# A binarized residual block on eight cores: the first convolution's box-sum term moves from TensorE products to a DMA broadcast with a VectorE scalar, and its border terms to GpSimd sums

## The chip, the cores and the metric

One Trainium2 chip, eight cores, one launch. Every core runs the same program on its own data. The metric is the device time of the slowest core in microseconds (us).

## The reference

```python
def binary_activation(x, alpha, beta):     # forward value: alpha * (sign((x - beta) / alpha) + beta)
def binarize_weight(w):                    # per output channel: sign((w - mean) / alpha_w) * alpha_w + mean
def conv3x3(x, w):                         # stride 1, padding 1, NCHW
def batchnorm(x, gamma, beta):             # mean and variance over batch, height, width, eps 1e-5
def maxout(x, pos, neg):                   # pos * relu(x) - neg * relu(-x)

a1 = binary_activation(x, alpha_a1, beta_a1)
out = maxout(batchnorm(conv3x3(a1, binarize_weight(w1)), g1, b1) + x, pos1, neg1)
x1 = out
a2 = binary_activation(out, alpha_a2, beta_a2)
out = maxout(batchnorm(conv3x3(a2, binarize_weight(w2)), g2, b2) + x1, pos2, neg2)
```

`x` is (32, 256, 28, 28) in float32, the weights are (256, 256, 3, 3).

The binarized weight is `sign * alpha_w + mean`, and `alpha_w` cancels in the normalization up to eps. So the convolution is a convolution of signs with signs (whole numbers), plus a term that is the same for all output channels up to a factor: `mean / alpha_w` times the sum of the input signs over all channels and the 3x3 window (the **box sum**), plus, where `beta` isn't 0, a sum of taps that differs at the image's border (the **mask** or border term).

## The kernel before, in words

**Split.** Each core computes the whole first convolution (all 256 output channels, since batch statistics and the second convolution need all), and then only 32 output channels of the second. Channels lie on partitions in two halves of 128. Images are taken in quads (`QUAD` = 4), since four images times 32 own channels fill the partitions in the second convolution.

**First phase, loop over n = 0 to 31.** The queues are written out by hand, one program per engine, tied by semaphores.
- SP loads image k into one of three slots of `xs` (`load_x`), once `q_ready` says that image k-3 has been read.
- ScalarE makes signs into `q` (`signs(n + 4)`, L638).
- TensorE computes three groups of 12 matmuls (`products(n, i)`, L496), each into a PSUM pair `prod[:, i]`. Both halves of the output channels are packed into one number: half 1 times 2046 plus half 0.
- ScalarE takes out the upper number (`upper`, L670), VectorE the lower one (`lower`, L896), which frees the PSUM pair. VectorE adds the groups in int16 (`add_group`, L904) into `conv[:, n]`.
- Once a quad TensorE sums the signs over channels (`channel_sums`, L449), ScalarE copies them to `sums` (L682), and GpSimd makes the 3x3 box sums from it in five instructions (`box_sums`, L1137 to L1148) into `box[:, g]`, fp16. Two images of a quad share one 32-row block of it, with the masks added in their own rows by `right_sums`.
- **Statistics**, three images behind (`LAG`). TensorE spreads box sum and border term over the 128 output channels with a matmul of `place` and `box` into the PSUM pair `term` (`stat_spread`, L462). VectorE adds it to `conv` with a sum over the image (`statistics`, L911, into `z`), and ScalarE squares `z` with a sum (`square`, L675). `halves_of(n)` gives the two half images for step n.
- `place` is made early in the loop. VectorE computes the values per channel (`position_values`), splits them into three bfloat16 parts and writes them into a matrix `D` (`rows`, at n = 1); TensorE turns it (`turn_rows(0)`) and ScalarE copies it (`copy_place(0)`). GpSimd does the same for the second convolution (`rows2`, at g = 1), turned at the end of the phase (`turn_rows(1)`, `copy_place(1)`).

On VectorE the order in step n is: statistic, `lower(n, 0)`, `add_group(n-1, 2)`, `lower(n, 1)`, statistic, `add_group(n, 1)`, `lower(n, 2)`.

**Between the phases.** Six half images of statistics are left after the last group. Then `norm_coefficients` makes mean, variance and scale, `rows` writes a second matrix with the scale in it, TensorE turns it, ScalarE copies it to `place`, and the first `normalize` (L941) starts the second phase.

**Second phase.** Per image: spread into PSUM (L462), `normalize` (L941), addition of x by GpSimd or TensorE, signs on ScalarE and VectorE, and per quad the second convolution; then its statistics and the last, elementwise phase. The change doesn't touch it.

## Time and profile before

| | |
|---|---|
| median of 3 runs | 456.02 us (454.65 to 456.07) |
| profiled execution, its time | 455.13 us |
| its span on the slowest core (core 0) | 453.3 us |
| spans of the other cores | 449.8 to 450.9 us |
| first group of the first convolution starts | 24.78 us |
| first `normalize` of the second phase starts | 271.62 us |
| busy: TensorE, VectorE, ScalarE, GpSimd | 371.0, 411.7, 341.4, 183.1 us |
| granted TensorE clock, mean of core 0 | 0.938 of full speed |

The profile is one execution, read on the slowest core; the span goes from the first to the last instruction, and the execution's time is 1.8 us longer. All times in the rows are counted from the span's start. "Busy" is the sum over the instructions of an engine with overlaps counted once. An instruction's duration is a little longer than its pitch in a row of like instructions, since the next one starts before the last one has drained.

### The profile page before, as it was taken

Reading aid. Unit: us, or ns where it says so; the run is one execution under the profiler, and the core shown is the slowest. Engines: PE = TensorE matmul, PEld = TensorE weight load, DVE = VectorE, ACT = ScalarE, POOL = GpSimd, SP = SyncE. Lnnn points to the kernel's source line nnn. Section 1 sums busy time; section 2 is a strip of 40 time slices with the busy share of each in tenths; the row PEclk is TensorE's granted clock in tenths of the full one; section 3 lists DMA queues with packets and bytes.
Section 4 is the critical chain, followed back from the end, with each engine's and each line's share of the span. In section 5 each row is a group of like instructions: output and inputs, shape, how many; then the busy total and the mean of one; then the engine's idle time right before and its main releaser. Section 6 shows DMA issues by size and latency. Waiting matters only on the chain.

```text
span 453.3 us, 7897 instructions; the slowest of 8 cores (449.8 to 453.3 us)
## 1 busy us (share of the span) xinstructions
PE 371.0 (82%) x3025; PEld 182.7 (40%) x3025; DVE 411.7 (91%) x624; ACT 341.4 (75%) x430; POOL 183.1 (40%) x159
## 2 busy tenths in 40 slices
PE   0189699999999999999999647786979777695962
PEld 0055354555555555555555212233433333233531
DVE  6679998989989898998989976899899999999886
ACT  1888778788888787887866548888879778797155
POOL 7002105440040400304022007579979798797222
PEclk9999899999999999999999855699998999999987
DMA  8957242423424324322060006785865757641006
GB/s 208 338 179 257 71 144 72 143 79 135 143 74 140 119 95 143 107 107 73 3 211 1 0 1 176 232 238 157 230 205 161 219 172 205 185 147 28 3 35 248
DMA packets 18277, 62.19 MB, mean 137 GB/s; under 512 B 2624, under 2 KB 3008, under 8 KB 18112
## 3 DMA queue, kind: packets, MB, share of 16 engines
q1 hardware_dynamic: 17664, 61.45, 43.5%
q8 instruction: 24, 0.39, 0.4%
q10 hardware_dynamic: 576, 0.24, 0.3%
q14 instruction: 13, 0.11, 0.1%
HBM read 55.26 MB, written 3.21 MB: 129 GB/s over the span
## 4 chain that ended last, share of the span: by engine, by line
PE 48%; DVE 22%; POOL 16%; issue 8%; ACT 4%; DMA 1%; DVEq 0%; POOLq 0%
PE prod L496 37%; POOL late L1156 5%; DVE late L941 4%; PE term L462 3%; DVE conv L957 3%; PE prod L511 3%; POOL late L1160 3%; DVE q L947 2%; POOL hor L1144 2%; ACT conv L643 2%; POOL vert L1137 2%; POOL box L1148 2%; PE prod L539 2%; DVE late L911 1%; DVE late L896 1%
## 5 line engine op out<-in xcount | busy, mean ns | idle before, releaser
L496 PE MATMUL prod<-q,w1t 128*128 128x392 f16 (+3 forms) x1152 | 204.4, 331 | 0.9 <-ACT w1t L724 0.6
L496 PEld LDWEIGHTS prod<-q,w1t 128*128 128x128 f16 x1152 | 107.5, 98 | 85.1 <-issue 14.3
L1137 POOL TENSOR_TENSOR vert<-sums 128x420 f16<-128x420 f16 x15 | 18.1, 1204 | 179.2 <-ACT sums L682 179.2
L702 ACT ACTIVATE q<-late,small 128x784 f16<-128x784 f32 x64 | 66.2, 1034 | 26.7 <-DVE q L947 21.0
L1156 POOL TENSOR_TENSOR late<-late,xs 128x784 f32<-128x784 f32 x32 | 61.1, 1911 | 43.8 <-DVE late L941 42.4
L670 ACT ACTIVATE late<-prod 128x784 int16<-128x784 f32 x64 | 52.7, 824 | 28.1 <-PE prod L496 28.1
L941 DVE SCALAR_TENSOR_TENSOR late<-conv,small,prod 128x784 f32<-128x784 int16 x64 | 64.4, 1020 | 8.7 <-PE prod L462 8.7
L904 DVE TENSOR_TENSOR conv<-conv,late 128x1568 int16<-128x1568 int16 x64 | 66.6, 1041 | 0.1
L911 DVE SCALAR_TENSOR_TENSOR late<-conv,term 128x784 f32<-128x784 int16 x60 | 57.9, 965 | 9.5 <-PE term L462 7.9
L704 ACT ACTIVATE w1t<-late,small 128x784 f16<-128x784 f32 x64 | 65.7, 1027 | 0.0
L896 DVE SCALAR_TENSOR_TENSOR late<-late,prod 128x784 int16<-128x784 int16 x64 | 61.7, 965 | 3.6 <-ACT late L670 3.6
L675 ACT ACTIVATE late<-late 128x784 f32<-128x784 f32 x64 | 54.4, 850 | 3.6 <-DVE late L911 3.6
L638 ACT ACTIVATE q<-xs,small 128x1568 f16<-128x1568 f32 x32 | 54.0, 1687 | 0.0
L511 PE MATMUL prod<-xs,c 128*128 128x392 f32 x96 | 47.0, 622 | 5.7 <-DVE late L941 5.4
L947 DVE TENSOR_TENSOR q<-q,w1t 128x1568 f16<-128x1568 f16 x32 | 43.1, 1346 | 0.4 <-ACT w1t L704 0.4
L539 PE MATMUL prod<-q,w2t 128*32 128x378 f16 (+3 forms) x792 | 39.7, 340 | 3.2 <-DVE conv L962 3.2
L670 ACT ACTIVATE conv<-prod 128x784 int16<-128x784 f32 x32 | 26.4, 824 | 16.2 <-PE prod L496 16.2
L462 PE MATMUL prod<-box,place 64*128 64x392 f16 x136 | 24.3, 369 | 12.7 <-DVE late L941 11.2
L896 DVE SCALAR_TENSOR_TENSOR conv<-conv,prod 128x784 int16<-128x784 int16 x32 | 30.9, 965 | 0.5 <-ACT conv L670 0.4
L511 PEld LDWEIGHTS prod<-xs,c 128*128 128x128 f32 x96 | 19.5, 226 | 23.2 <-DVE late L941 12.3
L539 PEld LDWEIGHTS prod<-q,w2t 128*32 128x32 f16 x792 | 19.7, 99 | 17.9 <-issue 6.1
L462 PE MATMUL term<-box,place 64*128 64x392 f16 x120 | 20.6, 339 | 3.7 <-DVE late L911 3.7
(166 smaller groups left out, 375.4 us busy)
## 6 DMA issues: line engine op xcount, KB each, us to landing
xs<-x SPq DMA_DIRECT2D x32, 784.0 KB, 4.5
xs<-x SPq DMA_DIRECT2D x64, 392.0 KB, 4.3
conv<-late SPq DMA_DIRECT2D x32, 98.0 KB, 3.9
out<-conv SPq DMA_DIRECT2D x8, 392.0 KB, 2.6
conv<-w SPq DMA_DIRECT2D x6, 384.0 KB, 8.1
conv<-w SPq DMA_DIRECT2D x1, 1152.0 KB, 16.7
c<-const ACTq DMA_DIRECT2D x1, 128.0 KB, 9.4
masks<-rows SPq DMA_DIRECT2D x1, 98.0 KB, 16.2
```

Of the source, the lines that this page charges most:

```text
L462: last = nc.tensor.matmul(bank[:, r, 0:TILE], place[part, n % QUAD, o, :], box[part, n // QUAD, :], start=start, stop=True)
L496: last = nc.tensor.matmul(prod[:, i, r, 0:TILE].rearrange(rc, c=SIDE)[:, part[0], part[1]], w1c[:, GROUP_CHUNKS * i + c, :], window(n, h, ...
L511: nc.tensor.matmul(prod[:, 1, r, 0:TILE], ident32, xs[:, m % X_SLOTS, 1, TILE * r:TILE * r + TILE], start=True, stop=False)
L539: last = nc.tensor.matmul(z2_bank(g, r)[OWN * j:OWN * j + OWN, 0:TILE].rearrange(rc, c=SIDE)[:, part[0], part[1]], w2t[:, h, tap, :], wind ...
L670: nc.scalar.activation(to.rearrange("p (r c) -> p r c", r=2), prod[:, i, :, 0:TILE], ACT.Copy, scale=1.0 / PACK).then_inc(upper_ready, 1)
L702: nc.scalar.activation(inner(m)[:, o, :, :], late[:, slot, o, :].rearrange(rc, c=SIDE), ACT.Sign, bias=bias_sign[:, o:o + 1], scale=scale_ ...
L704: last = nc.scalar.activation(other_sign[:, m % 2, o * PIX:(o + 1) * PIX], late[:, slot, o, :], ACT.Sign, bias=bias_sign[:, o:o + 1], scal ...
L896: stt(to.rearrange("p (r c) -> p r c", r=2), up.rearrange("p (r c) -> p r c", r=2), -PACK, prod[:, i, :, 0:TILE], ALU.mult, ALU.add).then_ ...
L904: tt(whole, whole, hl[:, n % 2, i - 1, :, :].rearrange("p o f -> p (o f)"), ALU.add).then_inc(ready, 1)
L911: stt(z[:, o, :].rearrange("p (r c) -> p r c", r=2), conv[:, n, o, :].rearrange("p (r c) -> p r c", r=2), 1.0, bank[:, :, 0:TILE], ALU.mul ...
L941: stt(late[:, slot, o, :].rearrange("p (r c) -> p r c", r=2), conv[:, m, o, :].rearrange("p (r c) -> p r c", r=2), scale[:, o:o + 1], prod ...
L1156: tt(late[:, slot, 0, :], late[:, slot, 0, :], xs[:, m % X_SLOTS, 0, :], ALU.add).then_inc(x_added, 1)
```

## The change

The statistics no longer use the masks. The box sum alone is a plane of whole numbers per image, the same for all channels: GpSimd makes it in float32, casts it to int16 (`total`), and DMAs on SP's queue read the row of each image and half image from its one partition and write it to all 128 (`spread_total` into `wide`, in place of what was the fourth slot of `late`, unused in this phase). `statistics` then computes `wide * boxval + conv`, with `boxval` a scalar per partition. `place` and its matrix aren't made in the first phase.

The border term's share in mean and variance is put in afterwards by formula. It needs, per channel, sums of the border lines, border columns and corners of `conv` and of the box sums: GpSimd accumulates these over the images (`add_edges`, `add_box_edges`) and works out constants once (`edge_values`). VectorE multiplies them in `edge_products`, ahead of the last statistic.

`halves_of` starts one step later, with three half images in steps 4 and 5. The channel sums go to the start of a quad's first image (quad 0: behind the first group of image 1), in the bank `term[:, 0]`. `turn_rows(1)` and `copy_place(1)` go from the end of the phase to image 12.

```diff
         def halves_of(n):
-            return range(2 * (n - LAG), 2 * (n - LAG) + 2) if n >= LAG else range(0)
+            if n <= LAG:
+                return range(0)
+            if n <= LAG + 2:
+                return range(3 * (n - LAG - 1), 3 * (n - LAG))
+            return range(2 * (n - LAG), 2 * (n - LAG) + 2)
...
+            def spread_total(m):
+                g, j = m // QUAD, m % QUAD
+                sp.wait_ge(total_done, g + 1)
+                if g:
+                    sp.wait_ge(stat_used, 2 * (m - QUAD) + 2)
+                    sp.wait_ge(edge_box_added, m - QUAD + 1)
+                for r in range(2):
+                    row = total_row(j, r)
+                    sp.dma_start(wide[:, j, TILE * r:TILE * r + TILE],
+                                 total[row:row + 1, :].rearrange("a (b f) -> a b f", b=1).to_broadcast([1, 128, TILE])).then_inc(wide_loaded[j], 16)
             for k in range(X_SLOTS, IMAGES):
                 sp.wait_ge(q_ready, k - X_SLOTS + 1)
                 load_x(k)
+                if k >= 2 * QUAD and k % QUAD == 0:
+                    for j in range(QUAD - 1):
+                        spread_total(k - 2 * QUAD + j)
+                if k >= 2 * QUAD and k % QUAD == 1:
+                    spread_total(k - 2 * QUAD - 1 + QUAD - 1)
+            for m in range(IMAGES - 2 * QUAD, IMAGES - QUAD):
+                spread_total(m)
...
                 for i in range(GROUPS):
                     products(n, i)
-                    for k in halves_of(n)[i:i + 1]:
-                        stat_spread(k // 2, k % 2)
-                    if i == 0 and n == 2:
+                    if i == 0 and n == 1:
                         channel_sums(0, 0)
...
-            def statistics(n, o, bank=term):
-                dve.wait_ge(stat_term, 2 * n + o + 1)
+            def statistics(n, o):
+                dve.wait_ge(wide_loaded[n % QUAD], 32 * (n // QUAD + 1))
                 dve.wait_ge(conv_ready, n + 1)
                 if n:
                     dve.wait_ge(squared, 2 * n + o - 1)
-                stt(z[:, o, :].rearrange("p (r c) -> p r c", r=2), conv[:, n, o, :].rearrange("p (r c) -> p r c", r=2), 1.0,
-                    bank[:, :, 0:TILE], ALU.mult, ALU.add, accum_out=zsum[:, o, n:n + 1]).then_inc(stat_used, 1)
+                stt(z[:, o, :], wide[:, n % QUAD, :], boxval[:, o:o + 1], conv[:, n, o, :], ALU.mult, ALU.add,
+                    accum_out=zsum[:, o, n:n + 1]).then_inc(stat_used, 1)
+            def edge_products():
+                count = IMAGES * PIX
+                dve.wait_ge(edge_ready, 1)
+                nc.vector.tensor_reduce(edge_z[:, :, 0:4].rearrange("p o (k a) -> p o k a", k=2), edge[:, :, :, :, :],
+                                        axis=AX.X, op=ALU.add)
+                link(copy(edge_z[:, :, 4:8].rearrange("p o (a b) -> p o a b", a=2), edge[:, :, 0, :, 0:SIDE:SIDE - 1]))
+                link(tt(edge_kz, edge_z, edge_k, ALU.mult))
+                link(nc.vector.tensor_reduce(edge_sum, edge_kz, axis=AX.X, op=ALU.add))
+                link(stt(edge_var, edge_sum, -2.0 / count, edge_var, ALU.mult, ALU.add))
...
-                if n == 1:
-                    rows(boxval, tapval, D_of[0])
...
+                if k < QUADS:
+                    tt(total_wide[:, :, :], hor[:, :, :], right_sums, ALU.add).then_inc(total_added, 1)
+                    pool.wait_ge(total_added, k + 1)
+                    for j in range(QUAD):
+                        if k:
+                            pool.wait_ge(wide_loaded[j], 32 * k)
+                    copy(total[:, :].rearrange(rc, c=SIDE), total_wide[:, :, :]).then_inc(total_done, 1)
+            def edge_values():
+                pool.wait_ge(values1_ready, 1)
...
+            def add_box_edges(n):
+                pool.wait_ge(wide_loaded[n % QUAD], 32 * (n // QUAD + 1))
+                plane = wide[:, n % QUAD, :].rearrange(rc, c=SIDE)
+                copy(edge_scaled[:, 0, :, :], plane[:, ends, :])
+                link(copy(edge_scaled[:, 1, :, :], plane[:, :, ends].rearrange("p r c -> p c r")))
+                tt(edge_box[:, :, :, :], edge_box[:, :, :, :], edge_scaled[:, :, :, :], ALU.add).then_inc(edge_box_added, 1)
+                pool.wait_ge(edge_box_added, n + 1)
+            def add_edges(n):
+                pool.wait_ge(conv_ready, n + 1)
+                plane = conv[:, n, :, :].rearrange("p o (r c) -> p o r c", c=SIDE)
+                copy(edge_new[:, :, 0, :, :], plane[:, :, ends, :])
+                link(copy(edge_new[:, :, 1, :, :], plane[:, :, :, ends].rearrange("p o r c -> p o c r")))
+                tt(edge[:, :, :, :, :], edge[:, :, :, :, :], edge_new[:, :, :, :, :], ALU.add).then_inc(edge_added, 1)
+                pool.wait_ge(edge_added, n + 1)
             for g in range(QUADS):
+                if g:
+                    for j in range(QUAD):
+                        add_box_edges(QUAD * (g - 1) + j)
                 box_sums(g)
+                if g == 0:
+                    edge_values()
                 if g == 1:
                     rows2()
+                if g:
+                    for j in range(QUAD):
+                        add_edges(QUAD * (g - 1) + j)
+            for n in range(IMAGES - QUAD, IMAGES):
+                add_box_edges(n)
+            for o in range(HALVES):
+                link(ts(edge_scaled[:, :, :, :], edge_box[:, :, :, :], boxval[:, o:o + 1], None, ALU.mult))
+                link(tt(edge[:, o, :, :, :], edge[:, o, :, :, :], edge_scaled[:, :, :, :], ALU.add))
+            for n in range(IMAGES - QUAD, IMAGES):
+                add_edges(n)
+            copy(edge_sum, edge_mean).then_inc(edge_ready, 1)
```

## Rows read from the trace of the kernel before

**Rows 1.** Windows, one quad: length, busy us per engine, granted clock, DMA share, GB/s:

```profile
128.10:155.80 27.70, 27.70 (x179) 14.41 (x178) 25.98 (x37) 23.18 (x34) 5.01 (x6) 1.00 0.35 117
```

**Rows 2.** The chain that ended last, over one quad: start us, us, engine, tile, line:

```profile
122.53 0.92 PE prod L449 x16
...
128.14 4.06 PE prod L496 x24
132.47 2.06 PE prod L496 x12
...
150.21 0.92 PE prod L449 x16
```

**Rows 3.** Timeline of VectorE, image period in steady state: start us, us, instruction:

```profile
154.43 0.97 DVE L896 SCALAR_TENSOR_TENSOR conv<-conv,prod 128x784 int16<-128x784 int16 x1
155.31 1.64 DVE L904 TENSOR_TENSOR conv<-conv,late 128x1568 int16<-128x1568 int16 x1
156.88 0.96 DVE L896 SCALAR_TENSOR_TENSOR late<-late,prod 128x784 int16<-128x784 int16 x1
```

**Rows 4.** Timeline of GpSimd in that stretch:

```profile
155.26 0.86 POOL L1145 TENSOR_TENSOR sums<-vert,masks 128x392 f16<-128x392 f16 x1
```

**Rows 5.** Line L911 on VectorE: count, shortest/median/longest in ns:

```profile
L911 DVE SCALAR_TENSOR_TENSOR late<-conv,term x60: 956/965/972, 55.6 to 261.5; 128x784 f32<-128x784 int16 x60
```

**Rows 6.** Timeline of GpSimd, the first box sums:

```profile
42.83 0.93 POOL L1137 TENSOR_TENSOR vert<-sums 128x420 f16<-128x420 f16 x1 [33.95 <-ACT sums L682]
43.84 0.89 POOL L1139 TENSOR_TENSOR vert<-vert,sums 128x420 f16<-128x420 f16 x1
...
46.54 0.95 POOL L1148 TENSOR_TENSOR box<-hor,sums 128x392 f16<-128x392 f16 x1
```

**Rows 7.** Timeline of GpSimd, start of `rows2`:

```profile
78.25 0.31 POOL L313 CAST boxpart<-small 128x1 bf16<-128x1 f32 x2 [5.02 <-issue]
...
79.19 0.31 POOL L313 CAST boxpart<-small 128x1 bf16<-128x1 f32 x2
```

**Rows 8.** GpSimd lines: count, shortest/median/longest in ns:

```profile
L317 POOL TENSOR_TENSOR small<-small,tappart x2: 208/620/1033, 78.9 to 79.8; 128x9 f32<-128x9 f32 x2
```

**Rows 9.** The same for the horizontal box sum:

```profile
L1144 POOL TENSOR_TENSOR hor<-vert x15: 838/841/1577, 44.8 to 418.7; 128x392 f16<-128x392 f16 x15
```

**Rows 10.** The same for the addition of the input:

```profile
L1156 POOL TENSOR_TENSOR late<-late,xs x32: 1840/1857/2695, 272.8 to 414.2; 128x784 f32<-128x784 f32 x32
```

**Rows 11.** The same for the last phase's line:

```profile
L1183 POOL TENSOR_SCALAR conv<-conv,prm,small x3: 992/1600/3442, 437.4 to 444.3; 128x784 f32<-128x784 f32 x3
```

**Rows 12.** Timeline of VectorE around GpSimd's longest L1183:

```profile
440.65 1.02 DVE L1100 SCALAR_TENSOR_TENSOR conv<-conv,small 128x784 f32<-128x784 f32 x1
...
442.54 1.02 DVE L1100 SCALAR_TENSOR_TENSOR conv<-conv,small 128x784 f32<-128x784 f32 x1
```

**Rows 13.** Timeline of VectorE, start of the first phase:

```profile
42.39 0.23 DVE L313 CAST boxpart<-small 128x2 bf16<-128x2 f32 x2
...
47.95 0.66 DVE L873 COPY late<-boxpart 128x12 bf16<-128x12 bf16 x8
```

**Rows 14.** Timeline of VectorE, images 5 and 6:

```profile
78.07 0.97 DVE L911 SCALAR_TENSOR_TENSOR late<-conv,term 128x784 f32<-128x784 int16 x1
...
79.85 0.97 DVE L904 TENSOR_TENSOR conv<-conv,late 128x1568 int16<-128x1568 int16 x1
```

**Rows 15.** Timeline of ScalarE, image 1:

```profile
38.03 0.84 ACT L670 ACTIVATE late<-prod 128x784 int16<-128x784 f32 x1
```

**Rows 16.** Timeline of VectorE, last statistic and first normalization:

```profile
262.43 0.97 DVE L911 SCALAR_TENSOR_TENSOR late<-conv,prod 128x784 f32<-128x784 int16 x1
...
271.62 2.91 DVE L941 SCALAR_TENSOR_TENSOR late<-conv,small,prod 128x784 f32<-128x784 int16 x3 [1.36 <-PE prod L462]
```

**Rows 17.** DMA by line: size, median us to landing:

```profile
conv<-late SPq DMA_DIRECT2D x32, 98.0 KB, 3.9
```

**Rows 18.** Landing of L366, one transfer per image:

```profile
DMA to landing us min/median/max: 2.1/3.9/6.5
```

More of the change, by code:

```diff
@@ L114, in binary_resnet_block @@
         tappart = sb("tappart", [128, HALVES, PARTS, TAPS], bf16)
-        small = sb("small", [128, 200], fp32)
+        small = sb("small", [128, 340], fp32)
+        total = sb("total", [128, TILE], i16)
+        total_wide = sb("total_wide", [128, ROWS, SIDE], fp32)
+        edge = sb("edge", [128, HALVES, 2, 2, SIDE], fp32)
+        edge_box = sb("edge_box", [128, 2, 2, SIDE], fp32)
+        edge_scaled = sb("edge_scaled", [128, 2, 2, SIDE], fp32)
+        edge_new = sb("edge_new", [128, HALVES, 2, 2, SIDE], fp32)
         tap_upper = sb("tap_upper", [128, TAPS], i16)
@@ L164, in binary_resnet_block @@
         t = [col(2) for _ in range(4)]
-        root, unused = col(2), col(2)
+        root, unused, idle = col(2), col(2), col(2)
+        edge_k, edge_z, edge_kz = (col(16).rearrange("p (o k) -> p o k", o=2) for _ in range(3))
+        edge_sum, edge_mean, edge_twice, edge_var, edge_square, whole_tap, center, mean_in, spread_in = (
+            col(2) for _ in range(9))
+        edge_corner, edge_corner2, edge_line2 = (col(8).rearrange("p (o a b) -> p o a b", o=2, a=2) for _ in range(3))
+        edge_pair, edge_pair2 = (col(4).rearrange("p (o a) -> p o a", o=2) for _ in range(2))
+        tap_rows = col(6).rearrange("p (o a) -> p o a", o=2)
         prod = ctx.enter_context(nc.psum_tensor("prod", [128, GROUPS, 2, 512], fp32))
@@ L278, in binary_resnet_block @@
         box_ready = sem("box_ready")
-        stat_term = sem("stat_term")
+        total_added = sem("total_added")
+        total_done = sem("total_done")
+        wide_loaded = [sem(f"wide_loaded{j}") for j in range(QUAD)]
+        values1_ready = sem("values1_ready")
+        edges_cleared = sem("edges_cleared")
+        edge_box_added = sem("edge_box_added")
+        edge_added = sem("edge_added")
+        edge_ready = sem("edge_ready")
         stat_used = sem("stat_used")
@@ L350, in _ @@
                     load_half(m, o)
+            for m in range(IMAGES - QUAD, IMAGES):
+                spread_total(m)
             for m in range(IMAGES):
@@ L486, in products @@
                     pe.wait_ge(w1_ready, i + 1)
-                if i == 1 and chan_quad(n) is not None:
-                    pe.wait_ge(chan_copied, chan_quad(n) + 1)
                 if i == 1 and n == TURN2:
@@ L571, in _ @@
                     tap_sums()
-            first = halves_of(IMAGES)[0]
-            for k in range(first, 2 * IMAGES):
-                b = (k - first) % (GROUPS + 1)
-                if b and k - first <= GROUPS:
-                    pe.wait_ge(lower_ready, GROUPS * (IMAGES - 1) + b)
-                stat_spread(k // 2, k % 2, prod[:, b - 1, :, :] if b else term, max(first, k - GROUPS))
-            turn_rows(1)
             pe.wait_ge(c32_loaded, 16)
             finish_input(0)
+            pe.wait_ge(lower_ready, GROUPS * IMAGES)
             turn_rows(2)
@@ L681, in copy_channel_sums @@
                     act.wait_ge(box_ready, k)
-                nc.scalar.activation(sums[:, :], chan_bank(k)[:, 0:SUMS],
+                nc.scalar.activation(sums[:, :], term[:, 0, 0:SUMS],
                                      ACT.Copy).then_inc(chan_copied, 1)
@@ L713, in _ @@
             act.wait_ge(cleared, 1)
-            nc.scalar.activation(unused, D_flat[0][:, 0:2], ACT.Sqrt)
+            nc.scalar.activation(unused, idle, ACT.Sqrt)
             for o in range(HALVES):
@@ L1036, in _ @@
                 lower(n, 2)
+                for k in halves_of(n)[2:3]:
+                    statistics(k // 2, k % 2)
                 if n == 0:
@@ L1056, in _ @@
             add_group(IMAGES - 1, 2, conv_ready)
-            first = halves_of(IMAGES)[0]
-            for k in range(first, 2 * IMAGES):
-                b = (k - first) % (GROUPS + 1)
-                statistics(k // 2, k % 2, prod[:, b - 1, :, :] if b else term)
+            for k in range(halves_of(IMAGES)[0], 2 * IMAGES):
+                if k == 2 * IMAGES - 1:
+                    edge_products()
+                statistics(k // 2, k % 2)
             norm_coefficients()
             dve.wait_ge(cleared, 2)
-            dve.wait_ge(rows_ready, 2)
-            rows(fboxval, ftapval, D_of[1], early=True)
+            dve.wait_ge(rows_ready, 1)
+            rows(fboxval, ftapval, D)
             for m in range(IMAGES + 3 * QUAD):
```

142 lines of the change are left out of this document (87 added, 55 removed).

## Prediction

> **What bounds the kernel now.** I read the windows first, then the chain that ended last, then the timelines of the engines in one quad. In a quad of 27.70 us of the first phase TensorE is busy all the time, VectorE 25.98 us, ScalarE 23.18 us, GpSimd 5.01 us, and the DMA engines 0.35 of it [rows 1]. The chain is made of TensorE's products alone: from one quad's channel sums to the next are 150.21 - 122.53 = 27.68 us, 6.92 us an image [rows 2]. Two groups of twelve products run from 128.14 to 132.20; the next group starts at 132.47. The 0.27 us between is what one `stat_spread` costs, and there are two an image. TensorE without them needs (4.06 + 2.06) = 6.12 us an image and 0.92 us of channel sums a quad: 25.4 us. So the part to be removed does lie on the path. VectorE is close behind: seven instructions an image at a pitch of 0.88 us [rows 3], 6.2 us.
>
> The third thing to see is a wait. The two-input `add_group` (L904) that starts at 155.31 takes 1.64 us instead of 0.97, and GpSimd's box sum began at 155.26 and ended at 156.12 [rows 3, 4]. L911, whose second input is in PSUM, never takes over 0.972 us in 60 executions [rows 5]. The wait goes the other way too: L317 0.21 or 1.03 us, L1144 0.84 or 1.58 [rows 8, 9]. A two-input VectorE instruction on SBUF and a GpSimd instruction exclude each other; GpSimd, when it comes too late, loses 0.74 to 0.82 us. Where such VectorE instructions follow each other directly it loses all of them: L1183 takes 0.99 us alone and 3.44 us beside three in a row [rows 11, 12].
>
> **TensorE and the start.** Removed per image: two spreads, 0.54 us. In the first phase's start `rows` on VectorE goes, 42.39 to 48.61, 6.2 us [rows 13], when TensorE waits for it. ScalarE's long sign of the second weights stands behind it, so I take 4 us of the 6. Statistics now start at image 4 instead of 3, three an image for two images, so at image 6 (78.07 before, [rows 14]) as many are done. Image 6 could start at 74.
>
> **VectorE.** `statistics` keeps its 784 columns but takes a per-partition scalar (L941 has one and takes 1.02 instead of 0.965 us [rows 16, 5]: 2.91 for three, so a pitch near 0.94): 0.1 us an image, 6.3 in all. More matters that both inputs are now in SBUF: instead of two instructions an image that exclude GpSimd there are four, and two of them adjacent (the second statistic and `add_group(n, 1)`).
>
> **GpSimd, priced one by one.** Five instructions on 1 to 9 elements go from 78.25 to 79.19, 0.94 us or 0.19 each [rows 7] (the longest of them alone 0.21 [rows 8]); one that is waited for adds a gap of 0.08 us (42.83 + 0.93 to 43.84 [rows 6]). A two-input one costs (0.84 - 0.19)/392 = 1.7 ns per element in fp16 [rows 9] to (1.84 - 0.19)/784 = 2.1 in fp32 [rows 10]; a one-input one (0.99 - 0.19)/784 = 1.0 [rows 11].
> - Box sums as before: 42.83 to 47.49, 4.66 us. New `total_wide` 0.95 + 0.1, cast to `total` 0.19 + 0.40 + 0.08: 6.4 us a quad, 51 us for eight.
> - `edge_values`: its 32 instructions on 2 to 8 elements are all waited for, 0.27 each: 8.6 us. `rows2`, as now: 25 at 0.19: 4.8 us.
> - `add_box_edges`: copies of 56 elements twice (0.45 with one gap 0.53), addition of 112 (0.43 + 0.08): 1.0 us. `add_edges`: copies of 112 twice (0.59), addition of 224 (0.66 + 0.08): 1.35. Both 32 times: 75 us.
> - Scaling and the last copy: 2 us.
>
> Together 141 us, between 135 (fp16 rate, unlinked copies overlapping) and 145. I take 140. Before it was eight box sums and `rows2`, some 42 us.
>
> **What exclusion adds.** Per image from 4 to 31: the first statistic and `add_group(n-1, 2)` cost GpSimd 0.72 us each (a little under the three rows, as not every meeting is a full one), the adjacent pair 0.72 + 0.90: 3.06 us, 28 times: 86. Images 1 to 3 and the end add 6: 92 us. At the least, with 0.6 a meeting and an instruction let in between the pair, 75; at the most, at 0.82, 104.
>
> GpSimd starts earlier than now: channel sums 0 are copied behind ScalarE's second `upper` of image 1, which ends at 38.87 [rows 15]; box sums start at 39.6. So GpSimd ends at 39.6 + 140 + 92 = 271.6 us. Per quad it needs 6.4 + 4 x 2.35 = 15.8 of its own and 12.2 of waiting: 28.0 us, where TensorE would need 25.4 and VectorE, at 6.3 to 6.6 an image, 25 to 26.5. So GpSimd becomes the bound: up to `total_done` of the third quad it has 45 us of work and 25 of waiting, which makes 110 us and, with 2.1 for the transfer [rows 18], 112, while VectorE reaches image 11 at 74 + 5 x 6.4 = 106; and a statistic that waits stands in front of `lower`, which frees TensorE's banks. SP, which waits for `total_done` too, has `load_x` queued behind it, but that is three images ahead of its use.
>
> The rule of the Trainium skill, page "SBUF — State Buffer", section "Who interferes with whom", is the same: a Vector instruction with two SBUF inputs and a GpSimd instruction that reads SBUF exclude each other for the whole instruction. By it the 92 us are owed; without it GpSimd would end at 180 us and cost nothing. L904's 1.64 us agrees with it.
>
> **The end.** Before, from the last statistic (262.43) to the first normalization (271.62) are 9.2 us [rows 16]. Now `edge_ready` (271.6) comes first, then `edge_products`, five dependent small instructions, 1.1 us, then the last statistic and the 9.2, with 0.3 for more links in `norm_coefficients`: 282.2, 10.6 us later than now. Moving `turn_rows(1)` and `copy_place(1)` out of the end gives nothing: both lay beside the chain there. The second phase is unchanged.
>
> **Sum.** The profiled execution took 455.1 us (span 453.3); plus 10.6 is 465.7. It lies 0.9 under the median of 456.02, so 466.5; I say 466. Break-even is GpSimd ending at 261.0.
>
> **Rivals.**
> - **GpSimd keeps up (faster).** Place: GpSimd's queue. Its end must come before VectorE's last statistics. With 135 us of work and 75 of waiting it ends at 249.6 and binds nothing. Then 26 images from image 6 fall from 6.92 to between 6.35 (TensorE) and 6.6 (VectorE with its own waits for GpSimd): 8 to 15 us, with the start's 4, less 1.4 at the end: 11 to 17 us, 439 to 445. For it: small instructions hold VectorE up little in the trace (L904 at 79.85 stands beside `rows2` and takes its 0.97 [rows 14]). Against: 232 us are needed where 210 are there.
> - **The transfers bind.** 64 DMAs of 98 KB, each reading one partition's row 128 times, share SP's queue with `load_x`. The nearest row is L366, of the same 98 KB from 32 partitions: 3.9 us median, 2.1 at the least [rows 17, 18]. If eight a quad serialize at 3.9 behind loads that take 0.35 of 27.7 = 9.7 us, a quad lasts 41 us, 13 more, and seven quads give 92: some 545 us. At 2.1 it is 26.5 us a quad and hidden; `load_x` takes 4.5 us to land but is spread over 6.9 us without ever holding up a sign in the quad, and a statistic wants its plane only some 10 us after it is sent, so I expect them hidden.
> - **VectorE's waits alone.** GpSimd keeps up, but VectorE waits 0.6 us at each of its four excluded instructions whenever a long box sum is under way (as L904 does): 7 sums a quad, 4 to 5 meetings, 3 us, and less for the small ones: about 28 us a quad, the old time, with only the start won: 452 to 456.
>
> For the second one, the Trainium skill, page "SBUF — State Buffer", section "Door 1: The DMA port swizzle (why [64,N] ≈ [32,N])", gives 27.6 GB/s for four partitions. An estimate from that page is 100,352 B / 27.6 = 3.6 us a transfer and nearly the 545 us. No row here shows a single partition as source.
>
> **How the numbers follow.** GpSimd as the bound 0.52, GpSimd keeps up 0.27, VectorE's waits alone 0.10, transfers 0.11. The bound's own range is, with work and waiting at their ends, 455 to 484 us. The overall range 440 to 484 leaves out the transfers and the fastest few of the second case. Faster by over 0.3% (1.4 us, about what a measurement of this kernel can tell from no change): 0.27 and half of the 0.10: 0.32. Within: 0.06, from the other half and the lower edge of the first. Slower: 0.62.
>
> **What would show it.** GpSimd busy above 200 us in the first phase without idle stretches; L911 on VectorE with a longest value near 1.6 us; VectorE waiting in L911 for DMA or GpSimd from the third quad on; `edge_products` waiting for GpSimd. TensorE's gap of 0.27 us gone. Wrong it is if GpSimd idles before each quad's channel sums (it keeps up), if landing of the new transfers grows to tens of us (they bind), or if GpSimd isn't held up by the statistics.

## The result, and the profile after

The changed kernel takes 480.38 us (median of 4, 480.27 to 481.42), the kernel before 455.33 in the same session (453.59 to 456.07). The ratio is 1.056, 95% interval 1.052 to 1.060: slower by 25 us. The sign was forecast, and 480.4 lies in the range of 440 to 484, but the cost is more than twice the 10.6 us of the sum. The profiled execution has a span of 479.6 us on core 6. Where a run below has one execution in which the cores of one die worked at a lower granted clock and took longer (463.05, 462.5 and 469.83 us in the runs with no border sums, with PSUM, and with no border sums and all rows), its ratio leaves that execution out and its median counts it.

First the page's busy times, then one quad in the windows (columns as in [rows 1]).

```profile
PE 356.0 (74%) x2889; PEld 180.8 (38%) x2889; DVE 418.8 (87%) x604; ACT 337.9 (70%) x429; POOL 334.1 (70%) x406
```

```profile
229.46:258.56 29.10, 25.41 (x162) 13.90 (x160) 27.42 (x37) 18.78 (x32) 23.40 (x32) 1.00 0.69 111
```

This quad takes 29.1 us instead of 27.7 [rows 1] (29.1 to 30.7 in the five from 110.43 on, from one quad's first transfer to the next), and no engine fills it: TensorE works 25.4 us, VectorE 27.4, GpSimd 23.4. Only the DMA share stands out, 0.69 where it was 0.35. When no engine fills a period, the chain has to be read. Over that quad it is (start us, us, engine, tile, line):

```profile
228.08 1.36 POOL total L1188
229.44 0.02 issue
229.46 0.48 SPq L380
...
231.94 3.21 SPq L380
...
238.83 1.90 SPq L380
240.73 0.04 issue
240.77 7.17 DMA late<-total
...
248.07 0.69 POOL edge_scaled L1243
...
249.55 1.73 POOL vert L1172
...
257.18 1.36 POOL total L1188
258.54 0.02 issue
258.56 0.48 SPq L380
```

It is a loop through three parties. `total_done` releases SP, which issues seven transfers of the quad in 11.3 us (229.46 to 240.73); the eighth lands 7.2 us after its issue began. (In the quads before, one `load_x` stands between the sixth and the seventh.) Only then does GpSimd do the fourth `add_box_edges` (1.5 us), and only behind that in its queue the next box sums, 9.0 us to the next `total_done`: 11.3 + 7.2 + 1.6 + 9.0 = 29.1. In the chain of before [rows 2] there were only TensorE's products.

The groups by line show who waits for the transfers, and the list of DMA issues how long they take (median us to landing; for L380 the issuing instruction in ns, shortest, median, longest).

```profile
L1243 POOL CAST edge_scaled<-late 128x56 f32<-128x56 int16 x32 | 18.3, 571 | 37.6 <-DMA late<-total 36.8
L932 DVE SCALAR_TENSOR_TENSOR late<-late,small,conv 128x784 f32<-128x784 int16 x64 | 71.4, 1119 | 16.5 <-DMA late<-total 16.2 <-ACT late L696 0.3
L925 DVE TENSOR_TENSOR conv<-conv,late 128x1568 int16<-128x1568 int16 x64 | 71.4, 1115 | 0.2
```

```profile
L380 SPq DMA_DIRECT2D late<-total x64: 475/1622/3275, 44.7 to 269.6; - x64
```

GpSimd stands 36.8 us in front of `add_box_edges` for a landing, VectorE 16.2 us in front of statistics, six times, with `lower` behind them. The 64 transfers land after 6.9 us (5.3 to 9.0), where the sum had taken 2.1 from [rows 18]; `load_x` behind them in the queue now takes 8.9 us instead of 4.5.

The end of the first phase, on VectorE; it answers to [rows 16]:

```profile
277.68 1.03 DVE L932 SCALAR_TENSOR_TENSOR late<-late,small,conv 128x784 f32<-128x784 int16 x1 [0.16 <-ACT late L696]
...
287.18 0.39 DVE L939 TENSOR_REDUCE small<-edge 128x8 f32<-128x224 f32 x1 [8.46 <-POOL small L1293]
...
288.29 1.03 DVE L932 SCALAR_TENSOR_TENSOR late<-late,small,conv 128x784 f32<-128x784 int16 x1
...
297.68 1.97 DVE L976 SCALAR_TENSOR_TENSOR late<-conv,small,prod 128x784 f32<-128x784 int16 x2 [1.37 <-PE prod L507]
```

VectorE had been idle for 8.46 us when GpSimd's `edge_ready` came. From there to the first normalization are 10.6 us (287.1 to 297.7), as forecast (1.1 + 9.2 + 0.3). The second phase lasts 181.9 us from there, before it was 181.7. So the loss lies ahead of the first normalization, which comes 26.1 us later than before (271.6). VectorE itself comes late, since the loop holds up all engines: its last statistic but one starts at 277.7, before at 261.5. The other 9.9 us are lost at the end, where it stands idle for GpSimd, which ends at 287.1; the sum had 271.6 for that.

### The profile page after: what moved, and what is told of

The parts are those of the page before. It is cut to its first block, busy times and chain, and to the rows that moved or that the text cites. A ratio compares the mean times of both kernels' runs of the same rounds, so it can differ in the third digit from the quotient of the medians.

```text
span 479.6 us, 8005 instructions; the slowest of 8 cores (474.3 to 479.6 us)
## 1 busy us (share of the span) xinstructions
PE 356.0 (74%) x2889; PEld 180.8 (38%) x2889; DVE 418.8 (87%) x604; ACT 337.9 (70%) x429; POOL 334.1 (70%) x406
## 4 chain that ended last, share of the span: by engine, by line
POOL 31%; DVE 17%; SPq 16%; issue 11%; DMA 11%; PE 8%; ACT 4%; DVEq 0%; POOLq 0%; ACTq 0%
SPq L380 14%; DMA late<-total 8%; POOL late L1261 4%; DVE late L976 3%; POOL vert L1172 3%; POOL vert L1174 3%; DVE conv L992 3%; POOL hor L1179 3%; DVE q L982 3%; DMA xs<-x 3%; POOL sums L1180 3%; POOL late L1265 2%; PE prod L528 2%; PE prod L571 2%; PE prod L543 2%
## 5 line engine op out<-in xcount | busy, mean ns | idle before, releaser
L528 PE MATMUL prod<-q,w1t 128*128 128x392 f16 (+3 forms) x1152 | 203.3, 336 | 27.6 <-DVE late L917 15.4
L528 PEld LDWEIGHTS prod<-q,w1t 128*128 128x128 f16 x1152 | 111.7, 100 | 118.5 <-issue 24.8
L932 DVE SCALAR_TENSOR_TENSOR late<-late,small,conv 128x784 f32<-128x784 int16 x64 | 71.4, 1119 | 16.5 <-DMA late<-total 16.2
L925 DVE TENSOR_TENSOR conv<-conv,late 128x1568 int16<-128x1568 int16 x64 | 71.4, 1115 | 0.2
L543 PE MATMUL prod<-xs,c 128*128 128x392 f32 x96 | 44.5, 593 | 9.3 <-DVE late L976 4.3
L1243 POOL CAST edge_scaled<-late 128x56 f32<-128x56 int16 x32 | 18.3, 571 | 37.6 <-DMA late<-total 36.8
L507 PE MATMUL prod<-box,place 64*128 64x392 f16 x128 | 23.1, 364 | 10.7 <-DVE late L976 10.7
L1172 POOL TENSOR_TENSOR vert<-sums 128x420 f16<-128x420 f16 x15 | 20.2, 1346 | 12.9 <-ACT sums L703 12.4
L691 ACT ACTIVATE conv<-prod 128x784 int16<-128x784 f32 x32 | 25.9, 809 | 3.7 <-PE prod L528 3.7
L571 PEld LDWEIGHTS prod<-q,w2t 128*32 128x32 f16 x792 | 20.1, 100 | 18.1 <-issue 5.8
```

The source lines that it names most:

```text
L528: last = nc.tensor.matmul(prod[:, i, r, 0:TILE].rearrange(rc, c=SIDE)[:, part[0], part[1]], w1c[:, GROUP_CHUNKS * i + c, :], window(n, h, ...
L543: nc.tensor.matmul(prod[:, 1, r, 0:TILE], ident32, xs[:, m % X_SLOTS, 1, TILE * r:TILE * r + TILE], start=True, stop=False)
L571: last = nc.tensor.matmul(z2_bank(g, r)[OWN * j:OWN * j + OWN, 0:TILE].rearrange(rc, c=SIDE)[:, part[0], part[1]], w2t[:, h, tap, :], wind ...
L691: nc.scalar.activation(to.rearrange("p (r c) -> p r c", r=2), prod[:, i, :, 0:TILE], ACT.Copy, scale=1.0 / PACK).then_inc(upper_ready, 1)
L925: tt(whole, whole, hl[:, n % 2, i - 1, :, :].rearrange("p o f -> p (o f)"), ALU.add).then_inc(ready, 1)
L932: stt(z[:, o, :], wide[:, n % QUAD, :], boxval[:, o:o + 1], conv[:, n, o, :], ALU.mult, ALU.add, accum_out=zsum[:, o, n:n + 1]).then_inc(s ...
```

## The experiments

All edits are to the changed kernel, except in the last experiment. The times of before were 454.55, 454.15, 453.65 and 454.2 us (medians) in the four sessions. The table gives the median time, GpSimd's end (its clearing of `D`, which follows `edge_ready`), the first normalization and the median landing of L380's transfers.

| run | us | GpSimd's end | normalization | landing |
|---|---|---|---|---|
| before | 455.33 | | 271.6 | |
| changed kernel | 480.38 | 287.1 | 297.7 | 6.9 |
| all rows as source | 467.21 | 271.7 | 282.3 | 2.0 |
| box sums first | 470.92 | 275.6 | 286.2 | 6.9 |
| no border sums | 457.65 | | 272.0 | 6.8 |
| statistics from PSUM | 458.31 | 264.7 | 275.3 | 6.9 |
| no border sums, PSUM | 446.06 | | 264.6 | 6.8 |
| no border sums, all rows | 456.37 | | | |
| all rows, PSUM | 449.11 | 250.2 | 261.7 | 2.4 |
| both halves from one side | 569.04 | 375.1 | 385.7 | 12.2 |
| rows further apart | 475.54 | 281.7 | 292.4 | 6.3 |
| two sources, sums first | 469.50 | 274.7 | 285.4 | |

**1. The source of the transfers.** The same 98 KB are written, but read from all partitions of `total`. The lower and upper planes then hold other numbers, so the box term is wrong.

```
-    total[row:row + 1, :].rearrange("a (b f) -> a b f", b=1).to_broadcast([1, 128, TILE])
+    total[:, :]
```

> The change, but every one of the 64 transfers reads all 128 partitions of total (its own row each) instead of one row 128 times; bytes, packets, order and waits are the same, the statistics then see other planes. Theory A (the single source row is what makes them slow): landing falls from a median of 6.9 us to 3 to 4, GpSimd's 36.8 us of waiting for them to under 12, the time to 457 to 468 us. Theory B (128 packets of 784 bytes and the queue are slow wherever they read): landing stays at 6 to 7 us and the time at 478 to 482.

467.21 us (467.03 to 467.61), 1.028 of before [1.026, 1.030]: 13.2 us better for one edited source. One line of GpSimd and the normalizations on VectorE (shortest, median, longest ns; first and last start us):

```profile
late<-total SPq DMA_DIRECT2D x64, 98.0 KB, 2.0
```

```profile
271.66 0.52 POOL L1295 MEMSET w1t<- 128x512 f32 x1
```

```profile
L976 DVE SCALAR_TENSOR_TENSOR late<-conv,small,prod x64: 1014/1018/1032, 282.3 to 424.3; 128x784 f32<-128x784 int16 x64
```

These are the 271.6 and the 282.2 of the sum, and theory A holds (457 to 468 us; the landing is even shorter than its 3 to 4). With transfers at the price it had put in, the total of the forecast holds. Its picture of a quad holds only in part. From one quad's channel sums on TensorE to the next:

```profile
144.10:172.40 28.30, 25.38 (x161) 13.95 (x160) 28.30 (x37) 22.61 (x35) 26.55 (x36) 1.00 0.47 154
```

VectorE is busy for all 28.30 us, where 25 to 26.5 were forecast. GpSimd, which was to need 28.0 us a quad and be the bound, starts its box sums every 26.2 to 26.5 us in these quads: it is behind and catches up. It does end after VectorE, which waits 3.6 us for it at the end (8.5 in the changed kernel).

**2. The order on GpSimd.** A complete kernel: the box sums go ahead of the previous quad's `add_box_edges`, so that `total_done` doesn't wait for the landings.

```
+    total = sb("total", [128, 2, TILE], i16)       # total[:, k % 2, :]
                 box_sums(g)
+                if g:
+                    for j in range(QUAD):
+                        add_box_edges(QUAD * (g - 1) + j)
```

> Complete kernel. GpSimd makes the box sums of a quad before it adds the box edges of the last one, and total has two buffers, so the next total no longer waits for the last quad's transfers. Theory A (a loop of total, eight transfers, last box edges, box sums sets the quad's 29.1 us): the loop is cut, GpSimd's waits for transfers fall under 8 us, part of it comes back as exclusion, GpSimd ends near 262 to 270 instead of 287, time 455 to 464. Theory B (GpSimd's load is the bound and the waits only fill what exclusion would take): 472 to 480.

470.92 us (469.22 to 471.11), 1.035 [1.033, 1.037]. The landings take as long (6.9 us), but the loop of the chain is cut: GpSimd no longer waits for one, VectorE only 2.4 us. So the order alone wins 9.5 us, with transfers as slow as before. The time lies between my two expectations (455 to 464 and 472 to 480), and GpSimd ends at 275.6, not at 262 to 270. What holds the quad now is VectorE:

```profile
172.00:200.00 28.00, 25.51 (x165) 13.89 (x164) 28.00 (x37) 22.52 (x35) 24.11 (x31) 1.00 0.72 144
```

It is busy for all 28.00 us, while GpSimd waits for channel sums again. The statistics take 1186 ns in the mean here, 1119 in the changed kernel: less waiting for landings, more exclusion.

**3. GpSimd without the border sums.** `add_box_edges` and `add_edges` are left out, so the border correction is missing.

```
             for g in range(QUADS):
-                if g:
-                    for j in range(QUAD):
-                        add_box_edges(QUAD * (g - 1) + j)
                 box_sums(g)
...
-                if g:
-                    for j in range(QUAD):
-                        add_edges(QUAD * (g - 1) + j)
```

> No border sums of conv and of the box planes on GpSimd (64 groups of three instructions left out, so the variance lacks that part); edge_values, transfers and statistics stay. Theory A (GpSimd's queue, its load and the loop through it, is the bound): TensorE and VectorE bind again, 6.4 to 6.7 us an image, 440 to 448 us. Theory B (transfers are too slow for the statistics by themselves): VectorE still waits for them in L932, over 455 us.

457.65 us (456.58 to 463.05), 1.006 [1.004, 1.008]: theory A (440 to 448) missed, and theory B's "over 455 us" came without its reason, as VectorE never waits for a landing here. GpSimd waits 112.6 us for channel sums (15.0 of them ahead of the first) and holds nobody's end, yet nothing is won on before. A quad in the windows, and two places in it:

```profile
200.05:227.47 27.42, 25.33 (x162) 13.96 (x161) 27.42 (x37) 22.50 (x35) 8.44 (x7) 1.00 0.68 106
```

```profile
204.60 1.55 DVE L931 SCALAR_TENSOR_TENSOR late<-late,small,conv 128x784 f32<-128x784 int16 x1
...
206.08 1.69 DVE L924 TENSOR_TENSOR conv<-conv,late 128x1568 int16<-128x1568 int16 x1
```

TensorE could do the quad in 25.3 us, as forecast, but VectorE is busy for all 27.42. A statistic takes 1.55 us and the addition behind it 1.69 (their shortest 1.02 and 0.96) where box sums run beside them. That is the third rival, "VectorE's waits alone", which put such a quad at about 28 us and the time at 452 to 456.

**4. Statistics with one SBUF input.** They read a bank of PSUM instead of `wide`, so their box term is left out, and they no longer exclude GpSimd; `place2` is turned at the end to keep the bank free.

```
-                stt(z[:, o, :], wide[:, n % QUAD, :], boxval[:, o:o + 1], conv[:, n, o, :], ALU.mult, ALU.add,
+                stt(z[:, o, :].rearrange("p (r c) -> p r c", r=2), term[:, 1:2, 100:100 + TILE].to_broadcast([128, 2, TILE]),
+                    boxval[:, o:o + 1], conv[:, n, o, :].rearrange("p (r c) -> p r c", r=2), ALU.mult, ALU.add,
```

> statistics reads a bank of PSUM instead of wide (so the box part is left out of the sums; transfers, waits and GpSimd's work stay), and the small matrix for the second convolution is turned at the end again. VectorE then has one SBUF input there, as before the change. Theory A (exclusion by the two statistics an image lengthens GpSimd's instructions): GpSimd's excess over the shortest durations falls from 65 us to 30 or less, a quad from 29.1 to 26.5 to 27.5, time 462 to 470. Theory B (exclusion by the statistics matters little, transfers set it): within 4 us of 480.

458.31 us (456.91 to 462.5), 1.007 [1.005, 1.009]: 22 us less than the changed kernel, more than theory A asked. The statistic's mean falls from 1119 to 1025 ns, and GpSimd's some 310 instructions of the first phase fall from 201.1 to 163.7 us in sum. Taken each at the shortest that any of these runs shows they make 132.3. So by this reckoning exclusion costs GpSimd 69 us in the changed kernel and 31 without the statistics' share. But it gets to its next landing earlier and waits longer for it:

```profile
L1245 POOL CAST edge_scaled<-late 128x56 f32<-128x56 int16 x32 | 12.3, 384 | 51.0 <-DMA late<-total 50.3
```

Two costs on one loop hide each other in part, so they have to be cut together as well.

**5. The two cuts together, and in pairs.** No border sums with statistics from PSUM (3 and 4), no border sums with all rows as source (3 and 1), and all rows with PSUM (1 and 4).

> The changed kernel with both of the other cuts at once: GpSimd sums no border taps, and the statistics read a bank of PSUM in place of `wide` (the 64 transfers still run, from the single row). What is left out is the border taps' correction and the box term of the first statistics. So it shows what the removal of `stat_spread` is worth once neither GpSimd's load nor its exclusion with the statistics is there. Theory A (the 457.65 us without border sums is VectorE's own waits for GpSimd at its four meetings an image, the third rival): with two of the four gone a quad falls from 27.4 us to 25.5 to 26.2, and the time to 444 to 449 us. Rival B (VectorE's own work or TensorE holds the quad at 27.4 us whatever GpSimd does): within 2 us of 457.65.

> The changed kernel without the border sums on GpSimd and with transfers that read all 128 partitions of `total` instead of one row (wrong box term, no border correction; the same bytes are written). Theory A (single-row transfers cost only through GpSimd's first copy of `add_box_edges`, which isn't there any more): 457 us within 1.5 of the run without border sums alone. Rival B (VectorE's statistics also wait for the late planes, or the DMA traffic slows others): 3 us or more below it.

> The changed kernel with transfers that read all 128 partitions of `total` and with statistics that read a bank of PSUM; the border sums on GpSimd run in full (the box term of the statistics is left out, that of the border sums is wrong). Theory A (what is left of GpSimd's lateness after the full-source run is exclusion with the statistics): GpSimd needs about 140 us of its own and 25 to 40 of waiting, so it ends about 205 to 225 us, off the path, and the time is that of TensorE and VectorE, 443 to 450 us. Rival B (GpSimd's own work binds): its end stays above 255 us and the time above 455.

446.06 us (443.99 to 447.56, 0.980 [0.977, 0.983]), 456.37 (455.19 upwards, 1.005 [1.002, 1.007], an interval that overlaps that of experiment 3) and 449.11 (447.16 to 449.88, 0.987 [0.985, 0.990]). The times are those of theory A in all three. In the last, GpSimd was to end at 205 to 225 us and ended at 250.2:

```profile
250.21 0.53 POOL L1297 MEMSET w1t<- 128x512 f32 x1
```

VectorE came to `edge_products` at 251.2 without a wait, so GpSimd was off the path there by only 1 us.

With border sums in full, 480.4 falls to 467.2 by quick transfers and to 449.1 by taking the statistics out of the exclusion: 13.2 and 18.1 us (in the other order 22.1 and 9.2, so neither share is a cause's own). Without border sums, slow transfers cost nothing measurable and the statistics' exclusion still 11.6 us (457.65 to 446.06). Of these 7.4 are seen ahead of the first normalization; why the stretch behind it differs between the two profiles stays open. So removing `stat_spread`, with the new start, does free about 8 us (446.06 beside 454.15), and the two-input statistics take back more than that.

**6. Where the slow source comes from.** Sources were four rows, each read 32 times (wrong box term); in a complete kernel two rows 64 times each (together with the order of experiment 2); one row for both halves (lower half's box term wrong); and, complete again, the totals of odd images two rows from those of even ones instead of one. The edits in this order:

```
+    total[0:4, :].rearrange("a (b f) -> a b f", b=1).to_broadcast([4, 32, TILE])
...
+    total[row:row + 3:2, g % 2, :].rearrange("a (b f) -> a b f", b=1).to_broadcast([2, 64, TILE])
+            sel[:, h, j, TOTAL_ROW + j + 2] = 1
...
-                    row = total_row(j, r)
+                    row = total_row(j, 0)
...
-            return 64 * r + 32 * (j // PAIR) + TOTAL_ROW + j % PAIR
+            return 64 * r + 32 * (j // PAIR) + TOTAL_ROW + 2 * (j % PAIR)
```

> The changed kernel with transfers that read four partitions of `total`, each 32 times, instead of one 128 times (wrong box term; the same bytes are written, in as many packets). Theory A (what makes the transfer slow is that all its reads hit one partition; that cost falls in proportion to the number of sources): landing falls from 6.9 us to about the 2.0 to 2.5 us of the full-source run, and the time to 467 to 470 us. Rival B (the cost is that of a broadcast source, with a step of zero, however many partitions it has): landing near 6.9 us and the time within 3 of 480.

> A complete kernel, nothing left out: the changed kernel with box sums ahead of `add_box_edges` and `total` in two buffers (as in the sums-first run), and with each total formed in two rows of the channel sums instead of one, so that a transfer reads two partitions 64 times each. Theory A (cost in proportion to the reads of one partition): landing about half of 6.9 us, 3.4 to 4.5, and the last of VectorE's waits for the planes go: 465 to 469 us. Rival B (a broadcast costs the same from two partitions as from one): 470.9 us as the sums-first run, within 1.5. By both it stays above the kernel before, since GpSimd's load and the exclusion are whole.

> The changed kernel, but both halves of a plane are read from the row of its upper half (partitions 26, 27, 58 and 59), where the changed kernel reads the lower half's from partitions 90, 91, 122 and 123 (so the box term of the lower half is wrong). Sources, packets and bytes are as many. Theory A (what binds a transfer is a read path that a few neighbouring partitions share, and the two halves use two of them in the changed kernel, 53 GB/s in all where its transfers run alone; one of them gives about 27, as the 22 GB/s of the four-source run from partitions 0 to 3 suggests): 27 GB/s in such a stretch, 3.7 us a transfer, 30 us for the eight of a quad and about 10 for the loads, so 40 us a quad against 29: 540 to 580 us. By the Trainium skill, page SBUF, State Buffer, section Door 1, those eight rows share two ports, one for the upper and one for the lower, so an estimate from its 27.6 GB/s a port is 3.6 us a transfer. Rival B (the source is slow because every engine reads one row, wherever it lies): 480 us within 3, and 53 GB/s.

> A complete kernel, nothing left out: the changed kernel with the totals of odd images in rows 28, 60, 92 and 124 instead of 27, 59, 91 and 123, so that neighbouring transfers of a quad read four different groups of four partitions where they now read two. Nothing else changes, the order neither. Theory A (groups of four neighbouring partitions share a read path, and transfers that follow each other in the queue overlap when they use different ones): the rate in the stretches where only these transfers run rises from 53 towards 100 GB/s, landing falls from 6.9 to 4 to 5 us, GpSimd's 36.8 us of waiting at its first copy mostly go, and the time falls to 468 to 474 us. Rival B (transfers of one queue are served one after the other, so only the two in flight count, or the path is per partition): 480 us within 3.

612.88 us (612.3 to 614.54, 1.351 [1.345, 1.357]), 469.50 (468.61 to 471.06, 1.035 [1.031, 1.039]), 569.04 (568.22 to 570.08, 1.253 [1.250, 1.257]) and 475.54 (474.85 to 476.43, 1.047 [1.044, 1.049]). Both theories of the first one fell: four sources are far slower than one. The windows, each in a stretch in which only these transfers run (last columns: granted clock, DMA share, GB/s), for the changed kernel,

```profile
232.00:244.00 12.00, 10.18 (x71) 5.28 (x70) 10.32 (x15) 8.20 (x13) 10.11 (x16) 1.00 0.77 51
```

for four sources,

```profile
232.00:245.00 13.00, 3.95 (x32) 1.76 (x31) 3.35 (x5) 2.70 (x5) 6.62 (x15) 0.80 0.20 22
```

for two sources,

```profile
244.00:255.00 11.00, 10.32 (x63) 5.67 (x60) 11.00 (x17) 7.47 (x13) 10.34 (x15) 1.00 0.14 45
```

and for one side, with a whole quad of it behind (columns alike):

```profile
212.00:222.00 10.00, 0.85 (x10) 0.28 (x3) 2.55 (x4) 1.47 (x3) 5.38 (x12) 0.77 0.77 27
251.09:292.40 41.31, 28.27 (x161) 14.73 (x160) 26.41 (x36) 23.06 (x34) 19.68 (x31) 0.88 0.66 79
```

The queue's packets tell how many DMA engines take part (packets, MB, share), first four sources, then two, then one side; the changed kernel has as many as the last.

```profile
q1 hardware_dynamic: 26112, 67.87, 41.2%
```

```profile
q1 hardware_dynamic: 25984, 67.87, 46.9%
```

```profile
q1 hardware_dynamic: 26880, 67.88, 64.0%
```

Over the 17,664 packets of before that is 132, 130 and 144 a transfer, 128 of data and 4, 2 and 16 others. I read that as four sources served by 4 DMA engines, two by 2 and one row by 16; the shares of 0.20, 0.14 and 0.77 of sixteen fit it. A 784-byte packet takes 38 ns (median of its records) with all rows as source and with two sources, 112 with four, 169 in the changed kernel and 362 from one side. From one side (rows 26, 27, 58 and 59) sixteen engines together get 27 GB/s, and the changed kernel, whose lower halves come from rows 90, 91, 122 and 123, gets 51. Only the rows differ between these two, so the path of the source binds, as theory A said. That the path is shared by neighbours, and is not one of each partition, is seen from the four rows 0 to 3: with 4 engines they get 22 GB/s together at 112 ns a packet, while two rows of different groups of four (as 26 and 28) get 45 with 2 engines at 38 ns. Transfers that follow each other add up when they use different paths.

The Trainium skill, page "SBUF — State Buffer", section "Door 1: The DMA port swizzle (why [64,N] ≈ [32,N])", gives four neighbouring partitions 27.6 GB/s on one port, and puts rows 26 and 58 on one and row 90 on another. The 27 and the 51 GB/s agree with it; an estimate from it for one side is 3.6 us a transfer, and SP's median issue there was 3.68 us. Its section "Can I just issue two DMAs to hit both halves?" says that two concurrent DMAs, one on a tile at partition 0 and one on a tile at partition 64, gain 6% and serialize; here, with one row at a time as source, the two sides together move almost twice what one moves, and for this case the measurement decides.

Rows further apart won 4.8 us, between the two expectations (468 to 474, and 480 within 3): GpSimd's wait falls from 36.8 to 19.1 us, landing only from 6.9 to 6.3, and where only these transfers run they move 55 GB/s. Why four such groups don't give twice the rate of two stays open; that only the two transfers in flight count, as rival B had it, would fit. Two sources with the sums first won nothing measurable on experiment 2. That is the time of its rival B, but not for B's reason, as a packet from two rows takes 38 ns and not 169: with that order GpSimd doesn't wait for the landings, and the transfers bind no longer. Theory A's landing can't be judged, since the profiles with two and four sources show none.

**7. The start alone.** The kernel before, with the change's start: GpSimd spreads the values into `D`, channel sums 0 follow image 1's first group, and statistics start at image 4, three an image for two images. Nothing is left out.

```
-                if n == 1:
-                    rows(boxval, tapval, D_of[0])
+                    copy(t[3], t[0]).then_inc(values1_ready, 1)
```

> The kernel before with only the change's new start: the position values are spread into `D` by GpSimd and not by VectorE, the first quad's channel sums follow image 1's first group, statistics start at image 4 and are three an image for two images. Nothing is left out. `stat_spread` stays. Theory A (the start is worth what the first statistic of image 6 showed in the changed kernel, 1.6 us): 452.5 to 453.5 beside 454.55, the interval just clear of no change. Rival B (the 4 us of the prediction): 450 to 451. Rival C: no gain, as TensorE waits for GpSimd's spread at image 4.

455.06 us (453.34 to 455.53), 1.001 [0.9995, 1.0025]: no gain that can be told; theory A's 452.5 to 453.5 missed. Rival C named no gain, but its reason isn't seen: GpSimd's spread ends at 50.4, 2 us before TensorE turns the matrix. The first statistic of image 6 starts at 75.96 instead of 78.07 [rows 14] and the first normalization at 270.3 instead of 271.6, so some 1.3 us of it last to there at most. The place of `rows` is taken by a wait on VectorE, for a ScalarE line that stands behind the long sign of the second weights (4.48 us):

```profile
47.06 0.97 DVE L902 SCALAR_TENSOR_TENSOR late<-late,prod 128x784 int16<-128x784 int16 x1 [3.23 <-ACT late L675]
```

No complete version came under the kernel before. The two that did, at 446 and 449, leave the statistics' box term out, and none of these runs gives them the box term without a second SBUF input.

## Why the prediction was wrong in size

- **TensorE: right.** The spreads' gaps went, and TensorE needs 25.3 us a quad, forecast 25.4.
- **The start: too large.** 4 us were taken for `rows`; image 6 came 1.6 us earlier (76.46). ScalarE's long sign cost 3.2 us of the 6.2, and in experiment 7 nothing was left in the total.
- **VectorE: too low.** Exclusion was priced in full for GpSimd, but VectorE got only 6.3 to 6.6 us an image, 25 to 26.5 a quad. It fills 28.3 us with border sums and quick transfers, 27.4 without any border sum, and 25.9 when the statistics don't exclude GpSimd either. "GpSimd keeps up", 439 to 445 us at 0.27, is therefore refuted: without GpSimd's border work the time is 457.65. The rival at 0.10 had the mechanism of that floor, at 452 to 456.
- **GpSimd's own work: right.** With all rows as source it takes 233.5 us from its first box sum to its end. Less 6.2 of waiting and 85 of exclusion that is 142, forecast 140 (135 to 145); the shortest durations alone, without the pauses between instructions, make 132.3.
- **Exclusion: right in kind, too large.** 92 us were forecast, 75 at the least. It is 69 in the changed kernel, where GpSimd often stands idle for a landing while VectorE runs. With quick transfers it is 85 (216.9 us in sum, less 132.3). The longest statistic is 1.69 us, forecast near 1.6. That the 271.6 was met to the tenth with quick transfers is luck: exclusion was put 7 us too high, and 6.2 us of waiting for channel sums and values were left out.
- **The transfers: the failed step.** They were priced at 2.1 us each and "I expect them hidden". They land after 6.9 us and take about 2.0 us each even back to back (51 GB/s), and the sum overlooked that GpSimd itself waits for them, with the next box sums queued behind `add_box_edges`. Only a wait of `statistics` was weighed. That put 36.8 us of waiting into GpSimd's time that was taken at nothing. Taken out, the total is 467.2 us; the forecast was 466. As VectorE then fills the quad, part of that agreement is luck too.
- **The transfer rival: its mechanism was there, at half its price.** It serialized all eight at 3.9 us and got 41 us a quad. The real source rows lie on two paths that add up, at about 2.0 us a transfer. With one path for both halves a quad does last 41.3 us.
- **The end: right.** 10.6 us from GpSimd's end to the first normalization.

## What to carry over

Price a transfer by where its bytes are read, not by its size alone: many reads of a few neighbouring partitions go at about the rate of one path (22 GB/s with 4 engines, 27 with 16). And ask of each new wait what stands behind it in its own engine's queue and whether that leads back to the producer; here producer, queue and consumer made a loop that no engine's busy share showed. To move work off a bound engine onto an elementwise one pays only if the new operand doesn't force a second SBUF input on it beside a busy GpSimd.

## What the runs showed of the hardware

- By the packet counts, the number of source rows sets how many DMA engines serve a broadcast transfer: one row 16 engines, two rows 2, four rows 4. More sources need not be quicker: rows 0 to 3 moved 22 GB/s, single rows alternating between two paths 51.
- Single rows 26, 27, 58 and 59 as sources share one path of 27 GB/s; with rows 90, 91, 122 and 123 in turn it is 51.
- Two engines that read two rows in different groups of four take 38 ns for a 784-byte packet and reach 45 GB/s, with the DMA share at 0.14; sixteen on rows such as 26 and 90 in turn need a share of 0.77 for 51 GB/s. A high DMA share can be queueing at the source.
- Exclusion between two-input VectorE instructions and GpSimd costs both: 69 to 85 us on GpSimd in the first phase, and on VectorE 27.4 us a quad instead of 25.9 even where GpSimd has little but the box sums to do.
